# Eight pairs of matmuls on zeros put around the first cross-attention scores, and a new order of work on all five engines

**Profiler page.** The page is one execution under the profiler, slowest core; times in us unless marked ns, Lnnn a source line. Parts: engine busy times, 40 slices in busy tenths (PEclk is TensorE's granted clock), DMA queues, the critical chain, the costliest instruction groups (busy, mean ns, idle before and its releaser), DMA issues.

```text
span 144.9 us, 3896 instructions; the slowest of 8 cores (142.5 to 144.9 us)
## 1 busy us (share of the span) xinstructions
PE 129.6 (89%) x1295; PEld 100.6 (69%) x1295; DVE 93.2 (64%) x196; ACT 69.2 (48%) x112; POOL 52.4 (36%) x62
## 2 busy tenths in 40 slices
PE   5999999999999995999817999899999999999930
PEld 2477655557875853775316977488999999999930
DVE  0249999965578978979977547535454633227871
ACT  0338893599664655980089414177332223143100
POOL 1030008899979671009000660020004802025521
PEclk9999999999999999689995559999999999999995
DMA  3998079077311157000040000000000000000022
GB/s 96 192 275 302 16 158 261 33 226 208 116 44 48 64 141 147 7 0 0 5 112 6 5 0 0 9 0 5 0 5 0 0 0 7 0 2 0 5 72 75
DMA packets 4451, 9.57 MB, mean 66 GB/s; under 512 B 1138, under 2 KB 2290, under 8 KB 4163
## 3 DMA queue, kind: packets, MB, share of 16 engines
q1 hardware_dynamic: 4208, 9.13, 22.9%
q10 hardware_dynamic: 191, 0.18, 0.7%
q0 software_dynamic: 32, 0.01, 0.0%
HBM read 8.18 MB, written 1.08 MB: 64 GB/s over the span
## 4 chain that ended last, share of the span: by engine, by line
PE 66%; DVE 13%; issue 10%; ACT 3%; DMA 2%; POOL 1%; DVEq 1%; POOLq 1%; ACTq 0%; SPq 0%
PE scores L1163 9%; PE pv L1297 6%; PE max_scores L1156 5%; PE max_scores L1248 4%; PE max_scores L1157 4%; PE max_scores L1158 4%; PE scores L1278 4%; PE chain L1156 3%; PE chain L1180 3%; PE chain L1158 3%; PE chain L1157 3%; DMA q<-maxima_t 2%; DVE rot L828 2%; PE pv L1191 1%; PE scores L1191 1%
## 5 line engine op out<-in xcount | busy, mean ns | idle before, releaser
L1163 PE MATMUL scores<-zeros 128*128 128x512 bf16 x75 | 22.2, 416 | 1.5 <-DVE zeros L975 1.5
L867 DVE TENSOR_REDUCE maxima<-max_scores 128x8 f32<-128x512 f32 x23 | 15.1, 687 | 7.6 <-PE max_scores L1248 7.4
L645 ACT ACTIVATE probs<-scores 128x512 f32<-128x512 f32 x24 | 13.9, 594 | 12.3 <-PE scores L1278 11.8
L527 POOL TENSOR_TENSOR rstd<-rstd,minus_half 128x1 f32<-128x1 f32 x12 | 7.1, 593 | 30.3 <-DVE rstd L921 29.5
L1297 PE MATMUL pv<-values,probs 128*64 128x64 f32 x384 | 16.8, 243 | 0.0
L1297 PEld LDWEIGHTS pv<-values,probs 128*64 128x64 f32 x384 | 15.3, 156 | 1.3 <-issue 0.9
L533 POOL TENSOR_TENSOR attn_w_then_hidden<-s_k,attn_w_then_hidden 128x512 fp32r<-128x512 f32 x7 | 9.0, 1289 | 15.4 <-ACT attn_w_then_hidden L685 15.4
L685 ACT ACTIVATE attn_w_then_hidden<-s_k 128x512 fp32r<-128x512 f32 x8 | 5.0, 631 | 13.6 <-DVE s_k L948 13.6
L1163 PEld LDWEIGHTS scores<-zeros 128*128 128x128 bf16 x75 | 6.5, 104 | 6.9 <-issue 3.6
L1278 PE MATMUL scores<-q,x_k 97*64 97x256 f16 x64 | 7.2, 312 | 4.0 <-DMA q<-maxima_t 2.9
L86 POOL TENSOR_TENSOR f_wd_lo<-probs,f_wd_hi 128x1024 fp32r<-128x1024 f32 x2 | 4.7, 2354 | 12.3 <-ACT f_wd_hi L78 12.3
(11 more groups left out here) (192 smaller groups left out, 372.7 us busy)
## 6 DMA issues: line engine op xcount, KB each, us to landing
probs<-in_late_w SPq DMA_DIRECT2D x2, 512.0 KB, 8.4
q<-in_f_wg SPq DMA_DIRECT2D x1, 1024.0 KB, 7.0
q<-in_f_wu SPq DMA_DIRECT2D x1, 1024.0 KB, 7.1
probs<-in_f_wd SPq DMA_DIRECT2D x2, 512.0 KB, 4.8
x_k<-in_x_T SPq DMA_DIRECT2D x2, 256.0 KB, 5.5
stream<-in_x_tok SPq DMA_DIRECT2D x1, 512.0 KB, 9.4
cos_sin<-cos_sin_table SPq DMA_DIRECT2D x1, 512.0 KB, 7.7
k_split_parts<-k SPq DMA_DIRECT2D x4, 128.0 KB
```

What stands on the lines that cost most here:

```text
L527: nc.gpsimd.tensor_tensor(rstd[:, t, pr:pr + 1], rstd[:, t, pr:pr + 1], minus_half[:], ALU.pow).then_inc(L.rstd, 1)
L645: nc.scalar.activation(PT[pr][:, bass.ts(x, 512)], psX[k % 2][:], ACT.Exp).then_inc(L.exp, 1)
L867: nc.vector.tensor_reduce(mx[t][:, bass.ts(m, 8)], max_banks(L, t)[m % len(max_banks(L, t))][:].rearrange("p (c k) -> p c k", k=SEQ), AX_X ...
L1163: nc.tensor.matmul(psX[1][:].rearrange("p (k n) -> p k n", n=P), zeros[:], zeros[:].rearrange("p (k n) -> p k n", k=1).to_broadcast([P, 51 ...
```

**Starting point.**

- time, median of 3 runs: 146.63 us (146.5 to 146.77)
- time of the profiled execution: 146.5 us
- its span on the slowest core (core 5): 144.9 us
- spans of the 8 cores: 142.5 to 144.9 us
- busy: PE, DVE, ACT, POOL: 129.6, 93.2, 69.2, 52.4 us

**Task.**

```python
x = _layernorm(x + _L0_attn_ref(x, Wq, bq, Wk, bk, Wv, bv, Wo, bo))      # 16 heads, causal, ALiBi
x = _layernorm(x + _L0_xattn_ref(x, ctx, pos, pos, Wq, Wkv, Wout, bout)) # 32 heads, axial rope on q and k
x = _layernorm(x + _L0_ffn_ref(x, w_gate, w_up, w_down))                 # silu(gate) * up, 1024 hidden
```

**Modification.** On PE a new helper, `hold_chain`, makes the same matmuls on zeros as `hold_clock`, but into `psJ[1]`, after a wait for the fourth `plain`. It is called eight times with 2: six times between `transpose_maxima(C, 0)` and the `hold_clock(2)` behind it, once behind `scores(C, 0, 3)` and once behind `attend(C, 0, 1)`. Beside that, calls change places in the lists of all engines; none is added or dropped. The diff's core, with what is spoken of below:

```diff
@@ SyncE
         move_rows(C, 0, 1)
+        load_ffn_down(1)
         load_rows(C, 0, 1)
         move_rows(C, 1, 1)
-        load_ffn_down(1)
+        load_rows(C, 1, 1)
         shift_row(C, 0)
-        load_rows(C, 1, 1)
         shift_row(C, 1)
@@ GpSimd
-        cw.split_low(pool, nc.gpsimd, "wo")
         by_cos(0)
-        zero_values(C, 0)
-        inverse_deviation(S, 0, 0)
-        out_bias(S, 1)
-        inverse_deviation(S, 0, 1)
-        cw.split_low(pool, nc.gpsimd, "wq")
-        by_cos(1)
-        zero_values(C, 1)
         for done in (*S.qkproj, S.vproj):
             pool.wait_ge(done, NT)
         waits_alone(pool)
         pool.dma_start(K3[C][C.SPLIT:C.ROWS_X].bitcast(F16), a["x_k_rows"].to_broadcast([1, NT, NG * TOK]))\
             .then_inc(C.const_rows, 16)
+        inverse_deviation(S, 0, 0)
+        zero_values(C, 0)
+        inverse_deviation(S, 0, 1)
+        cw.split_low(pool, nc.gpsimd, "wo")
+        cw.split_low(pool, nc.gpsimd, "wq")
+        by_cos(1)
+        zero_values(C, 1)
@@ ScalarE
         rot_high(1)
-        fw.split_high(act, "wd0")
         plain(2)
...
         plain(3)
+        fw.split_high(act, "wd0")
         rot_high(3)
@@ VectorE
         normalise(S, 1, 1)
+        variance(S, 1, 0)
         rot_low(1)
         swapped(2)
-        variance(S, 1, 0)
         plus_eps(S, 1, 0)
...
         maxima(C, 1, 7)
+        attn_low(C, 0, 0)
         shifts(C, 1)
-        attn_low(C, 0, 0)
@@ TensorE
+        def hold_chain(n):
+
+            pe.wait_ge(C.plain, 2 * NT)
+            for _ in range(n):
+                nc.tensor.matmul(psJ[1][:].rearrange("p (k n) -> p k n", n=P), zeros[:],
                                  zeros[:].rearrange("p (k n) -> p k n", k=1).to_broadcast([P, 512 // P, P]),
                                  start=True, stop=True, skip_group_check=True)
...
         transpose_maxima(C, 0)
+        hold_chain(2)
+        hold_chain(2)
+        hold_chain(2)
+        hold_chain(2)
+        hold_chain(2)
+        hold_chain(2)
         hold_clock(2)
         scores(C, 0, 0)
         scores(C, 0, 1)
         scores(C, 0, 2)
         attend(C, 0, 0)
         scores(C, 0, 3)
+        hold_chain(2)
         attend(C, 0, 1)
+        hold_chain(2)
         max_scores(C, 1, 0)
...
         scores(C, 0, 7)
         transpose_attn(C, 0, 0)
+        residual(C, 0)
         transpose_maxima(C, 1)
         attend(C, 0, 7)
-        residual(C, 0)
         project_out(C, 0, 0)
```

More of the change, by code:

```diff
@@ L979, in _ @@
         low(0, 0, 2)
+        third_copy(dve, nc.vector, S, 0, 0)
         low(0, 0, 3)
-        third_copy(dve, nc.vector, S, 0, 0)
         low(0, 1, 0)
-        low(0, 1, 1)
         spread_q(S, 0, 0)
         spread_q(S, 0, 1)
+        low(0, 1, 1)
         low(0, 1, 2)
+        low(0, 1, 3)
         third_copy(dve, nc.vector, S, 0, 1)
-        low(0, 1, 3)
         low(1, 0, 0)
+        maxima(S, 0, 0)
+        third_copy(dve, nc.vector, S, 1, 0)
         low(1, 0, 1)
-        maxima(S, 0, 0)
+        low(1, 0, 2)
+        low(1, 0, 3)
         maxima(S, 0, 1)
-        third_copy(dve, nc.vector, S, 1, 0)
         maxima(S, 0, 2)
         maxima(S, 0, 3)
-        low(1, 0, 2)
-        low(1, 0, 3)
+        spread_q(S, 1, 0)
+        shifts(S, 0)
         low(1, 1, 0)
-        spread_q(S, 1, 0)
+        spread_q(S, 1, 1)
         low(1, 1, 1)
-        shifts(S, 0)
         low(1, 1, 2)
-        spread_q(S, 1, 1)
         low(1, 1, 3)
@@ L1024, in _ @@
         rot_low(0)
+        normed(S, 0, 0)
+        normed(S, 0, 1)
         normalise(S, 1, 0)
-        normed(S, 0, 1)
         swapped(1)
@@ L1104, in _ @@
         gated(0, 0)
+        hidden(0, 0)
         pair_sums(C, 1, 0)
         variance(C, 1, 0)
+        plus_eps(C, 1, 0)
         attn_low(C, 1, 1)
-        hidden(0, 0)
         gated(0, 1)
-        plus_eps(C, 1, 0)
+        hidden(0, 1)
         pair_sums(C, 1, 1)
-        hidden(0, 1)
-        gated(0, 2)
-        hidden(0, 2)
         variance(C, 1, 1)
         plus_eps(C, 1, 1)
+        gated(0, 2)
         normed(C, 1, 0)
+        hidden(0, 2)
         normed(C, 1, 1)
@@ L1123, in _ @@
         gated(1, 1)
+        hidden(1, 0)
         add_residual(0, 0)
-        hidden(1, 0)
         hidden(1, 1)
         gated(1, 2)
+        hidden(1, 2)
         pair_sums(F, 0, 0)
-        hidden(1, 2)
         variance(F, 0, 0)
+        plus_eps(F, 0, 0)
         gated(1, 3)
         hidden(1, 3)
-        plus_eps(F, 0, 0)
         add_residual(0, 1)
@@ L1412, in _ @@
         residual(S, 0)
+        scores(S, 0, 0)
         max_scores(S, 1, 0)
         max_scores(S, 1, 1)
-        scores(S, 0, 0)
         scores(S, 0, 1)
+        attend(S, 0, 0)
         max_scores(S, 1, 2)
@@ L1419, in _ @@
         scores(S, 0, 2)
-        attend(S, 0, 0)
         attend(S, 0, 1)
-        transpose_maxima(S, 1)
         scores(S, 0, 3)
         project(0, 1)
+        transpose_maxima(S, 1)
         transpose_attn(S, 0, 0)
@@ L1433, in _ @@
         project_out(S, 0, 1)
+        scores(S, 1, 2)
+        scores(S, 1, 3)
         attend(S, 1, 0)
         attend(S, 1, 1)
-        scores(S, 1, 2)
         residual(S, 1)
-        scores(S, 1, 3)
         transpose_input(S, 0)
@@ L1493, in _ @@
         attend(C, 0, 2)
+        attend(C, 0, 3)
         max_scores(C, 1, 2)
         max_scores(C, 1, 3)
-        attend(C, 0, 3)
         attend(C, 0, 4)
+        scores(C, 0, 5)
         max_scores(C, 1, 4)
-        scores(C, 0, 5)
+        scores(C, 0, 6)
         max_scores(C, 1, 5)
-        scores(C, 0, 6)
+        attend(C, 0, 5)
         max_scores(C, 1, 6)
-        attend(C, 0, 5)
+        attend(C, 0, 6)
         max_scores(C, 1, 7)
-        attend(C, 0, 6)
         scores(C, 0, 7)
         transpose_attn(C, 0, 0)
+        residual(C, 0)
         transpose_maxima(C, 1)
         attend(C, 0, 7)
-        residual(C, 0)
         project_out(C, 0, 0)
```

64 lines of the change are left out of this document (33 added, 31 removed).

**Estimate beforehand.** The slowest core was taken as bound by PE's half clock after a pause. Core 5: 144.9 - 3.0 - 0.2 = 141.7; the others' longest: 142.9 - 0.7 - 0.2 = 142.0, plus 1.6 gives 143.6 us; range 142.5 to 145.7.

**After the run.** The kernel now needs 2.2% less time.

The changed kernel takes 143.57 us (143.42 to 143.68, 6 runs) against 146.73 us (146.5 to 147.24, 6 runs) of the kernel before on the same chip: a ratio of 0.978, 95% interval 0.9764 to 0.9797. The profiled execution took 143.5 us.

The account below looks back on a forecast made before the run.

Parts of the forecast that it names:

- The hole filled and the clock held: Ahead of the first cross scores: twelve new matmuls fill PE's 2.38 us pause, push those scores 0 to 0.2 us, counted 0.
- The two pairs behind the scores cost 0: Behind the first cross scores: 0.86 us at full clock fits; at half clock `max_scores` would come 1.4 us later.
- the rival "slower": New matmuls don't prevent the clock's fall before the two pairs, which delay `max_scores(C, 1, 0)` by 1.4 us; 147.7 us; 11 in 100.
- 2.27 us from core 3's clock: Second cross half, `max_scores` to transposition of the maxima: core 5 gains what core 3 already has, 10.04 - 7.77 us.
- 0.7 more from full clock, about 7.1 us on each core: Same stretch: core 3 also starts at half clock, so full clock gives every core 0 to 1.2 us more, taken as 0.7.
- The end of that stretch, 0 to 0.4 of loss: Around the second cross transposition: moved `attn_low` and `residual` fall in existing waits; price 0, or 0.4 us without cover.
- The tail, 0 within 0.2: Feed-forward part: PE without pause from 94 to 130 us, then a tail in kept order; 0, with 0.2 either side.
- The dip around slice 16: The granted clock is below full around slice 16 of the page; named at the start, given no gain in the sum.
- From 42 to 58, a gain of 0.2: Rope and norm stretch led by DVE: 0.35 us gained from its wait, 0.15 lost through POOL; 0.6 gained to 0.3 lost.
- PE has no pause until 42, so nothing can be gained there: Up to 42 us: PE runs without pauses, so reordering ahead of that point can gain nothing.
- The slowest core: After the change the longest of the four early-recovering cores is slowest, at 142.0 us of span; core 5 at 141.7.
- The range of the first case: Clock held and gains as summed: 142.6 us (all upper ends) to 144.6 (no gain beyond core 3's, losses full); 66 in 100.

**Why the prediction was right, and where its steps missed.**

*The hole filled and the clock held*: right, and shown by taking the pairs out and putting them in alone. The first scores are 0.16 us later behind their transposition, inside the 0 to 0.2. It is covered as forecast: `max_scores(C, 1, 0)` comes 8.05 us behind the transposition before and 8.07 after, and 0.33 and 0.36 us behind the end of DVE's L859, so DVE still sets it.

*The two pairs behind the scores cost 0*: right with the clock held; without them PE stands 1.45 us there, and the time is the same. The price at half clock, 1.4 us, was right as well (1.0 to 1.5 in the kernel with the two alone), but the rival "slower" put their bringing the clock back at no change at best; with them alone the kernel is 0.6 us faster than without any.

*2.27 us from core 3's clock*: right. *0.7 more from full clock, about 7.1 us on each core*: missed; it was 0.12, 7.65 us. Two things were mis-sized. The first maxima still come 0.57 us behind `max_scores` where 0.4 was counted, and DVE keeps pauses of 0.49 and 0.17 us between its steps, so that its part shrank from 6.79 to 6.62 only. And the moved `residual` was priced at 0 for lying in PE's wait of 0.23 us; at full clock PE needs 0.85 us for it and starts it at 85.83, so the transposition waits for it and not for the maxima, 0.25 us. Without the move the stretch is 7.40.

*The end of that stretch, 0 to 0.4 of loss*: this is the step that failed. It gave 0.98 us on core 5. 0.38 are the `residual` gone ahead, for 0.25 paid above. The rest is mostly PE's wait for the shift row, 0.51 us, that went when the row came down from 3.4 to 2.0 us. I took the 3.37 us for the cost of that DMA. A view of the queues beside it would have shown the packet in its midst, and the core's three other shift rows, 2.10 us for the one of the same 16 KB and 1.8 for the two of 8 KB, that it was no usual price.

*The order on SP, 0*: right (0.0 with it undone). *The tail, 0 within 0.2*: right, 50.84 to 50.78.

*The dip around slice 16*: named in the first paragraph and then put at nothing, with no reason given. It cost cores 4 and 5 0.4 us before, and core 5's gain holds these 0.42.

*From 42 to 58, a gain of 0.2*: 0. Both halves of the sum were argued about DVE and POOL. `by_sin(1)` did get in first. On core 5 after, against the earlier trace rows:

```profile
47.69 1.72 POOL L509 TENSOR_TENSOR rot<-rot,cos_sin 128x512 f32<-128x512 f32 x1
...
47.48 0.80 DVE L828 TENSOR_TENSOR rot<-rot,cos_sin 128x512 f32<-128x512 f32 x1
...
49.52 0.69 DVE L836 TENSOR_TENSOR rot<-rot 128x512 f32<-128x512 f32 x1 [0.31 <-POOL rot L509]
```

DVE's went from 1.44 to 0.80 us and POOL's from 1.26 to 1.72: whichever starts second is stretched, as the Trainium skill's rule of the shared ports has it (SBUF — State Buffer, the section on SBUF's two separate sides). It gave nothing, because the sum of both products waits for POOL's (0.31 us, L836), and because PE's own zeros bound the stretch. The 0.57 of DVE's wait for `plain(2)` is 0.51 after, as `plain(2)` now waits for PE and not for the weight split.

*"PE has no pause until 42, so nothing can be gained there"*: missed by 0.38 us. From the first `residual` to the first transposed input PE stands 0.3 to 0.4 us in either trace, but the same 238 matmuls keep it busy for 16.42 us before and 15.99 after: busy time is not fixed work, and the order of the same calls changed its length. Why it did was not looked into.

*The slowest core*: forecast as 142.0 of span from the cores that recovered early, it is 141.9 on cores that started a microsecond late. That the number agreed to 0.03 us is luck, because two misses met: core 5 came to 140.8 instead of 141.7, and the spread of the starts, of which the forecast had nothing ("spans within 1 us"; they are 1.8 apart), put the time back.

*The range of the first case*: its upper end, 144.6, does not follow from its own terms. No gain beyond core 3's and the losses of 0.3 and 0.4 at their ends give 142.9 + 0.7 + 1.6 = 145.2, which is inside the stated 145.7.

**What to carry to other kernels.**

Where cores of one program differ in their granted clock, look for the pause ahead of the fall, fill that first, and fill it whole: half of the fill here left five of eight cores falling. Fill at full clock costs nothing only while something else sets the end of the stretch; one pair in another stretch was worth 0.33 us by its absence. And before a DMA's time is taken as its price, compare it with its siblings and look at what else is on the queues.

**What the runs showed of the hardware that was not expected.**

- With a 16 KB packet of instructions in the midst of a transfer of 80 small packets, it landed 3.2 to 3.7 us behind its issue, against 2.0 with the packet ahead of it; fifteen of its sixteen parts were in at 2.0.
- With pauses of 1.01 to 1.09 us, five cores of a program lost the clock and three kept it; and which cores of the kernel before get it back late, at 84 us and more instead of 80.4 to 80.8, changes between executions.
- Two pairs of zeros at half clock, 1.03 us each, brought the clock back so much sooner that they were worth 0.6 us net, though they delayed the work behind them by more than a microsecond.
